# Matmuls on the identity left out of a transformer block's opening, and a fill of ones cut into eight pieces

## Chip, cores and metric

One Trainium2 chip, eight cores, each running the same program on its own share of the data. Two cores share one of the four batches: each takes every second token as its queries (1024 of 2048) and works with all 2048 tokens as keys. The time is device microseconds of the slowest core.

## What is computed

```python
xn = layernorm(x)                                   # x: 4 x 2048 x 256
q, k, v = heads(xn @ Wq + bq), heads(xn @ Wk + bk), heads(xn @ Wv + bv)   # 16 heads of 16
energy = einsum('bhqd,bhkd->bhqk', q, k) + bias_table[clip(i - j + N - 1)]
att = softmax(energy / (sqrt(256) * clip(temperature, 0.1, 10)))
attention = heads_joined(att @ v) @ Wp + bp
ffn = gelu(xn @ binarized(w1).T + b1) @ binarized(w2).T + b2
out = x + attention + ffn
```

## The kernel before

**One list orders everything.** The string ORDER holds one letter for every step of the kernel; the function that decodes it gives each letter its arguments in turn, and every engine walks the same list and takes the steps that are its own. So each engine's order is fixed in advance, and semaphores alone join the engines. SyncE issues every DMA, in the same order. The change leaves the list as it is.

**The opening** (about the first 40 us of the span) works on x in four chunks of 512 tokens, in the order 0, 2, 1, 3. For each chunk VectorE takes the statistics (`moments_of`, L983 and L986), ScalarE the root (L835), VectorE the reciprocal and the shift (`weigh`, L992 and L993); ScalarE then normalises four tiles of 128 tokens (L842), TensorE turns each of them by two transposes (`turn_x`, L559), ScalarE takes the high half of the turned chunk in f16 (`take_high`, L853, two halves), and VectorE the low half (`take_low`, L999, two halves). A weight matrix is scaled and split too: its largest magnitude is taken (L1024), multiplied into a diagonal (`w_diag`, L1030 for q and k, L1038 for v: a VectorE `tensor_scalar` on an f32 128x128 tile in SBUF), spread over the partitions by one TensorE matmul (`spread_bound`, L577) and inverted by a few 128x1 steps of VectorE (`inverse`, L1043 to L1048; `value_factors`, L1066 to L1073). ScalarE then makes the high half (L848) and VectorE the low half (L1080).

**The first projections** (`early_qk`, L591) are six items (k of chunk 0, q of chunk 0, k of chunks 2, 1, 3, q of chunk 1), counted here from 0 to 5. Each is six f16 matmuls of 512 columns in two halves of three; item 0 has its halves before and between the turns of the second chunk in the list, item 2 around those of the third. The result goes over ScalarE (`take_early`, L858), VectorE (`part_of`, L1007), GpSimd (`low_part`, L1305) and a DMA (L412, L413) to the stacks of which the maxima are made (L642 on TensorE, L1098 on VectorE). `take_early` of items 4 and 5 stands in ScalarE's order behind the signs and magnitudes of w1 (L920, L922).

**Then** come the projections of v (`values`, L619) mixed with the maxima, the first scores (L663) and exponentials (L887), and the product of the exponentials with V (`times_v`, L689), first at some 63 us. From there on the heads follow one another to the end.

**Matmuls on the identity.** Three places of TensorE's program multiply the f32 identity by itself and use nothing of the result: `warm` at L583 (8 matmuls at the start, 13 after `turn_bias`; both stay), one matmul ahead of each of the 16 tiles in `turn_x` (L556, WARM_TURN = 1), and two ahead of each of the six items in `early_qk` (L600, WARM_PROJECT = 2). Each matmul of this kind shows as two records in the trace. In `turn_x` it stands ahead of the wait for the tile, in `early_qk` ahead of the waits for the weights and for the chunk.

**The fill of ones.** `v_ones` holds V with 16 further columns for each head, all 1, by which the sums of the softmax are made. GpSimd fills them (`ones_beside_v`, L1283) with one memset of 4096 elements per partition, right behind the two memsets of the stacks (L1268). Behind it stand the clearing of `w_last` (L1272, L1274), then `factors` (L1390 to L1397, behind `inverse`), `scale_bias` (L1290) and `split_bias` (L1296 to L1298). TensorE waits for the fill only ahead of its first L689.

Of the kernel before, what the change touches and what calls it, by code (L numbers as in the profile page):

```python
# [23 lines left out]
HDIM = EMB // HEADS  # L24
# [13 lines left out]
QT = TOKENS // P  # L38
VCOLS = 32
# [39 lines left out]
EARLY = [("k", 0), ("q", 0), ("k", 2), ("k", 1), ("k", 3), ("q", 1)]  # L79
FIRST_OF = (0, 0, 1, 2, 3, 4)  # L80
WARMING, WARMING_AFTER = 8, 13
WARM_TURN, WARM_PROJECT = 1, 2
FIRST_LOADS = [2 * sum(1 + (EARLY[i][0] == "q") for i in range(len(EARLY)) if FIRST_OF[i] == f) for f in range(5)]

LATE = [("k", c) for c in range(CHUNKS)] + [("q", c) for c in range(QCHUNKS)]
# [150 lines left out]
def at_least(engine, sem, value):  # L236

    if value > 0:
        engine.wait_ge(sem, value)


def build(nc, x, wq, bq, wk, bk, wv, bv, wp, bp, tab, temperature, w1t, b1, w2t, b2, out):
    with ExitStack() as ctx:
        def sb(name, shape, dt=F32):
            return ctx.enter_context(nc.sbuf_tensor(name, shape, dt))

        def sem(name):
            return ctx.enter_context(nc.semaphore(name))
# [65 lines left out]
        v_ones = sb("v_ones", [P, QT, HEADS, VCOLS])  # L314
# [43 lines left out]
        ident_ok, consts_ok, v_ones_ok = sem("ident_ok"), sem("consts_ok"), sem("v_ones_ok")  # L358
# [42 lines left out]
        def head_round(h):  # L401
            return h // QCHUNKS, h % QCHUNKS
# [144 lines left out]
        def _(pe):  # L547
# [130 lines left out]
            def times_v(h, quad):  # L678

                n, _ = head_round(h)  # L680
                tiles = range(TILES * h + 4 * quad, TILES * h + 4 * quad + 4)
                pe.wait_ge(ring_taken, EXP_DONE[tiles[-1]])
                if h == quad == 0:
                    pe.wait_ge(v_ones_ok, 1)
                if quad == 0:
                    at_least(pe, att_copied, h)
                for g, tile in enumerate(tiles):
                    key_tile = OT * (tile % 2) + (tile % TILES) // 2
                    last = pe.matmul(ps[g * VCOLS:(g + 1) * VCOLS, ATT_BANK, :], v_ones[:, key_tile, n, :],  # L689
                                     exps[:, tile % RING, :], start=quad == 0, stop=quad == QUADS - 1)  # L690
                last.then_inc(pv_done, 1)
# [102 lines left out]
            for kind, args in STEPS:  # L794
# [5 lines left out]
                elif kind == "spread_bound":  # L800
                    spread_bound(*args)
                elif kind == "early_qk":
                    early_qk(*args)
                elif kind == "max":
                    max_unit(*args)
                elif kind == "exp":
                    scores(*args)
                elif kind == "pv":
                    times_v(*args)
                elif kind == "sum":  # L810
                    sum_att(*args)
                elif kind == "turn":
                    turn_peak(*args)
                elif kind == "v":
                    values(*args)
                elif kind == "late":
                    late_qk(*args)
                elif kind == "alpha":
                    alphas(*args)
                elif kind == "hidden":  # L820
                    hidden(*args)
                elif kind == "y":
                    ffn_out(*args)
                elif kind == "o_turn":
                    turn_o(*args)
                elif kind == "project":
                    project_o(*args)
                elif kind == "last_tile":
                    last_tile(*args)
# [398 lines left out]
        def _(pool):  # L1228
# [51 lines left out]
                                   ALU.mult).then_inc(w_last_ok, 1)  # L1280

            def ones_beside_v():
                pool.memset(v_ones[:, :, :, HDIM:VCOLS], 1.0).then_inc(v_ones_ok, 1)  # L1283
                pool.wait_ge(v_ones_ok, 1)

            near, rest = bias32[:, :, 0:VARIED], tab_in

# [112 lines left out]
            for kind, args in STEPS:  # L1400
                if kind == "low_early":
                    low_early(*args)
                elif kind == "factors":
                    factors()
                elif kind == "scale_bias":
                    scale_bias(*args)
                elif kind == "split_bias":
                    split_bias(*args)
                elif kind == "ones_beside_v":
                    ones_beside_v(*args)  # L1410
                    clear_last()
                elif kind == "peak":
                    split_peak(*args)
                elif kind == "att_split" and args[0] < ROUNDS - 1:
                    split_att(*args)
                elif kind == "magnitudes":
                    sum_magnitudes(*args)
                elif kind == "late" and args[-1] == 1:
                    parts_late(*args[:-1])
                elif kind == "alpha" and args[-1] == 3:  # L1420
                    widen_bv()
                elif kind == "scales":
                    scale_signs()
                    scale_last()
                elif kind == "split":
                    split_hidden(*args)
                elif kind == "base":
                    add_base(*args)
# [41 lines left out]
```

## Time and profile before

| | |
|---|---|
| median of 3 runs | 419.54 us (419.19 to 476.56) |
| the profiled execution's own time | 419.29 us |
| its span on the slowest core (core 1) | 417.5 us; the others 414.3 to 416.3 us |
| TensorE busy on core 1 | 401.8 us, 96% |
| VectorE, ScalarE, GpSimd busy | 374.6, 353.7, 197.7 us |

The profile is of one execution. Its span runs from the first to the last instruction of a core; the time of an execution is that of the slowest core and holds 1.79 us around that span here (419.29 less 417.5). The granted clock is the share of TensorE's full clock that its records show: 1.00 is 2.4 GHz, 0.50 is 1.2 GHz.

### The profile page before, as it was taken

The numbers are of one execution on the slowest core, as the hardware profiler recorded it, in microseconds if no ns is written. First come the engines' busy times: TensorE is split into PE (matmuls) and PEld (weight loads), VectorE is DVE, ScalarE is ACT, GpSimd is POOL, SyncE is SP. The second block draws the span as 40 slices with busy tenths as digits, with TensorE's granted clock in tenths as the row PEclk, the third lists the DMA queues.
The fourth block names the chain that finished last, engine by engine and source line by source line (L and its number), as shares of the span: only waits on it lengthen the run. The fifth ranks groups of instructions, "written<-read, shape, count | busy, mean of one in ns | idle before, by whom it ended". The sixth has DMA issues, their size and how long they took to land.

```text
span 417.5 us, 8797 instructions; the slowest of 8 cores (414.3 to 417.5 us)
## 1 busy us (share of the span) xinstructions
PE 401.8 (96%) x3159; PEld 150.2 (36%) x3159; DVE 374.6 (90%) x783; ACT 353.7 (85%) x390; POOL 197.7 (47%) x271
## 2 busy tenths in 40 slices
PE   6699999999999999999999999999999999999996
PEld 6565633323332323222343332222223232532363
DVE  5976989999999999999999999999999999898634
ACT  1678648899999999999977989999999989789870
POOL 8733613242957465634220269665355362274220
PEclk9799989999999999999999999999999999999999
DMA  7633153523032312132322040224222221300002
GB/s 195 196 73 100 37 116 66 111 40 80 0 79 57 86 27 70 40 102 42 80 44 75 4 115 3 55 64 81 40 54 80 40 79 22 99 2 16 2 2 100
DMA packets 22517, 26.91 MB, mean 64 GB/s; under 512 B 5270, under 2 KB 15194, under 8 KB 22474
## 3 DMA queue, kind: packets, MB, share of 16 engines
q1 hardware_dynamic: 22474, 26.35, 26.2%
q8 instruction: 25, 0.41, 0.4%
q14 instruction: 18, 0.15, 0.1%
HBM read 18.72 MB, written 1.20 MB: 48 GB/s over the span
## 4 chain that ended last, share of the span: by engine, by line
PE 82%; DVE 7%; ACT 5%; issue 3%; POOL 2%; DMA 1%; ACTq 0%; POOLq 0%; DVEq 0%
PE ps L689 27%; PE ps L642 19%; PE ps L663 13%; PE ps L591 4%; ACT exps L887 3%; PE ps L619 3%; DVE peaks L1098 2%; PE ps L673 2%; PE ps L758 2%; PE ps L778 2%; PE ps L759 2%; PE ps L701 1%; PE ps L742 1%; PE ps L556 1%; PE ps L743 1%
## 5 line engine op out<-in xcount | busy, mean ns | idle before, releaser
L1098 DVE TENSOR_REDUCE peaks<-ps 128x1 f32<-128x512 f32 x448 | 283.1, 684 | 13.6 <-PE ps L642 10.5
L887 ACT ACTIVATE exps<-ps,exp_scale 128x1024 f32<-128x1024 f32 x256 | 268.4, 1115 | 11.9 <-PE ps L663 9.6
L689 PE MATMUL ps<-exps,v_ones 128*32 128x512 f32 x1024 | 135.9, 604 | 0.1
L642 PE MATMUL ps<-k_stack,q_stack 48*128 48x512 f16 x512 | 135.2, 384 | 0.7 <-DVE peaks L1098 0.2
L663 PE MATMUL ps<-q_stack,k_stack 50*128 50x512 f16 x512 | 109.5, 382 | 1.7 <-ACT exps L887 1.2
L642 PEld LDWEIGHTS ps<-k_stack,q_stack 48*128 48x128 f16 x512 | 36.5, 93 | 110.3 <-DVE peaks L1098 82.4
L1352 POOL TENSOR_SCALAR peak_rest<-peak 128x4 f32<-128x4 f32 x32 | 7.1, 221 | 119.8 <-DVE peak L1103 89.0
L1095 DVE CUSTOM_DVE_ANT_0 ps<-ps,bias_max 128x512 f32<-128x512 f32 x64 | 42.8, 714 | 0.8 <-PE ps L642 0.5
L663 PEld LDWEIGHTS ps<-q_stack,k_stack 50*128 50x128 f16 x512 | 25.6, 93 | 45.7 <-ACT exps L887 33.4
L689 PEld LDWEIGHTS ps<-exps,v_ones 128*32 128x32 f32 x1024 | 20.5, 108 | 40.5 <-issue 38.0
L1239 POOL TENSOR_TENSOR early<-early,zero_col 128x512 f16<-128x512 f32 x16 | 16.6, 1040 | 21.6 <-DVE x_in L1123 12.4
L1239 POOL TENSOR_TENSOR odd_parts<-early,zero_col 128x512 f16<-128x512 f32 x15 | 15.6, 1040 | 13.2 <-ACT early L894 9.2
L894 ACT ACTIVATE early<-ps 128x512 f32<-128x512 f32 x31 | 18.6, 600 | 2.1 <-PE ps L689 1.5
L1362 POOL TENSOR_TENSOR early<-early,hid_inverse 128x512 f32<-128x512 f32 x16 | 16.6, 1039 | 6.6 <-ACT qk_val L939 6.6
L1325 POOL TENSOR_TENSOR early<-early 128x512 f16<-128x512 f32 x16 | 18.5, 1158 | 1.3
L1366 POOL TENSOR_TENSOR hid_parts<-early,hid_parts 128x512 f16<-128x512 f32 x16 | 18.6, 1160 | 0.6
L1325 POOL TENSOR_TENSOR odd_parts<-early,odd_parts 128x512 f16<-128x512 f32 x15 | 17.4, 1157 | 1.2
L673 PE MATMUL ps<-bias_exp,flip 64*128 64x128 f16 (+1 forms) x256 | 17.7, 242 | 0.0
L1305 POOL TENSOR_TENSOR k_part<-qk_val,k_part 128x512 f16<-128x512 f32 x8 | 9.4, 1171 | 16.9 <-DVE k_part L1007 12.0
L1239 POOL TENSOR_TENSOR hid_parts<-early,zero_col 128x512 f16<-128x512 f32 x16 | 16.6, 1038 | 0.8
L673 PEld LDWEIGHTS ps<-bias_exp,flip 64*128 64x128 f16 x256 | 13.4, 94 | 4.8
L758 PE MATMUL ps<-sign,hid_parts 128*128 128x256 bf16 x64 | 14.9, 275 | 0.0
(170 smaller groups left out, 449.3 us busy)
## 6 DMA issues: line engine op xcount, KB each, us to landing
bias_max<-bias_dram SPq DMA_DIRECT2D x16, 640.0 KB, 4.6
bias_exp<-bias_dram SPq DMA_DIRECT2D x32, 80.0 KB, 3.0
x_in<-in_x SPq DMA_DIRECT2D x4, 512.0 KB, 7.5
q_stack<-q_part SPq DMA_DIRECT2D x30, 64.0 KB, 2.4
k_stack<-k_part SPq DMA_DIRECT2D x30, 64.0 KB, 2.3
k_stack<-k_part SPq DMA_DIRECT2D x34, 32.0 KB, 2.0
q_stack<-q_part SPq DMA_DIRECT2D x34, 32.0 KB, 2.0
hid_parts<-in_w1t SPq DMA_DIRECT2D x1, 1024.0 KB, 11.2
```

Of the source, the lines that this page charges most:

```text
L642: pe.matmul(ps[:, max_slot(place), :], q_stack[rows, n % SLOTS, queries], k_stack[rows, n % SLOTS, pair * CHUNK:(pair + 1) * CHUNK], start ...
L663: last = pe.matmul(ps[:, bank + half, :], k_stack[rows, n % SLOTS, i * P:(i + 1) * P], q_stack[rows, n % SLOTS, c * CHUNK:(c + 1) * CHUNK] ...
L673: last = pe.matmul(ps[:, bank + half, 0:width], flip16[rows, at:at + P], bias_exp[rows, part, HALF * low + 2 * P - width:HALF * low + 2 * ...
L689: last = pe.matmul(ps[g * VCOLS:(g + 1) * VCOLS, ATT_BANK, :], v_ones[:, key_tile, n, :], exps[:, tile % RING, :], start=quad == 0, stop=q ...
L758: pe.matmul(dst, hid_high[:, m, cols], sign2[:, m, :], start=m == 0, stop=False)
L887: act.activation(exps[:, at:at + len(tiles), :], ps[:, bank:bank + len(tiles), :], ACT.Exp, scale=exp_scale[:, 0:1]).then_inc(ring_taken, 1)
L894: act.activation(att, ps[:, ATT_BANK, :], ACT.Copy).then_inc(att_copied, 1)
L1095: dve.tensor_tensor_reduce(out=src, in0=src, in1=near, scale=1.0, scalar=-3.0e38, op0=ALU.add, op1=ALU.max, accum_out=into).then_inc(unit_ ...
L1098: dve.tensor_reduce(into, src, AX.X, ALU.max).then_inc(unit_done, 1)
L1239: return pool.tensor_tensor(to, what, zero_col[:, 0:1].to_broadcast([P, what.shape[1]]), ALU.add)
L1325: pool.tensor_tensor(parts[:, 1, :], att, parts[:, 0, :], ALU.subtract).then_inc(att_split, 1)
L1366: pool.tensor_tensor(hid_low[:, m, :], val, hid_high[:, m, :], ALU.subtract).then_inc(hid_ok, 1)
```

## The change

Both counts of the inner identity matmuls go to 0, so L556 (16 matmuls) and L600 (12) vanish. The memset of the ones is cut along the tiles of V into eight, of 512 elements per partition each; GpSimd waits for each by its semaphore ahead of the next, and TensorE now waits for 8 counts instead of 1. The list of steps is unchanged.

```diff
-WARM_TURN, WARM_PROJECT = 1, 2
+WARM_TURN, WARM_PROJECT = 0, 0
...
                 if h == quad == 0:
-                    pe.wait_ge(v_ones_ok, 1)
+                    pe.wait_ge(v_ones_ok, QT // 2)
...
             def ones_beside_v():
-                pool.memset(v_ones[:, :, :, HDIM:VCOLS], 1.0).then_inc(v_ones_ok, 1)
-                pool.wait_ge(v_ones_ok, 1)
+                for t in range(0, QT, 2):
+                    pool.memset(v_ones[:, t:t + 2, :, HDIM:VCOLS], 1.0).then_inc(v_ones_ok, 1)
+                    pool.wait_ge(v_ones_ok, t // 2 + 1)
```

## Rows read from the trace of the kernel before

**Rows 1.** The spans view: each core's first-to-last instruction and mean granted clock

```profile
core 1: 417.5 us, clock 0.988
...
core 7: 414.3 us, clock 0.999
```

**Rows 2.** Timeline of PE, cores 0, 1, 7 (start us, us, what, count)

```profile
63.60 1.06 PE L689 MATMUL ps<-exps,v_ones 128*32 128x512 f32 x8
...
65.29 1.07 PE L689 MATMUL ps<-exps,v_ones 128*32 128x512 f32 x8
...
62.13 1.07 PE L689 MATMUL ps<-exps,v_ones 128*32 128x512 f32 x8
```

**Rows 3.** Timeline of DVE on core 4

```profile
9.23 2.85 DVE L1030 TENSOR_SCALAR exps<-ident,ends 128x128 f32<-128x128 f32 x1
...
13.44 1.40 DVE L983 BATCH_NORM_STATS2 stats<-x_in 128x6 f32<-128x256 f32 x4
...
20.38 0.67 DVE L1038 TENSOR_SCALAR exps<-ident,ends 128x128 f32<-128x128 f32 x1
...
21.17 1.05 DVE L993 SCALAR_TENSOR_TENSOR shift<-moments,rstd 128x4 f32<-128x4 f32 x1
22.14 1.27 DVE L999 SCALAR_TENSOR_TENSOR xt_low<-ps,xt_high 128x512 f16<-128x512 f32 x2
```

**Rows 4.** Timeline of POOL on core 4

```profile
8.49 3.52 POOL L1283 MEMSET v_ones<- 128x4096 f32 x1
12.06 0.32 POOL L1272 MEMSET w_last<- 128x257 f32 x1
...
18.79 1.51 POOL L1296 TENSOR_SCALAR exps<-exps 16x512 f32<-16x512 f32 x1
20.36 0.60 POOL L1297 CAST exps<-exps 16x512 f16<-16x512 f32 x1
21.05 1.15 POOL L1298 TENSOR_TENSOR exps<-exps 16x512 f16<-16x512 f32 x1
```

**Rows 5.** Timeline of PE on core 4 (in brackets: idle before, releaser)

```profile
5.89 5.13 PE L583 MATMUL ps<-ident 128*128 128x128 f32 x26
...
17.54 0.38 PE L591 MATMUL ps<-xt_high,w_high 128*128 128x512 f16 x1 [2.18 <-DVE xt_low L999]
...
28.51 0.38 PE L591 MATMUL ps<-xt_high,w_high 128*128 128x512 f16 x1 [0.90 <-DVE xt_low L999]
...
33.73 0.38 PE L591 MATMUL ps<-xt_high,w_high 128*128 128x512 f16 x1 [0.60 <-DVE xt_low L999]
33.94 0.38 PE L591 MATMUL ps<-xt_low,w_high 128*128 128x512 f16 x1
...
35.43 0.71 PE L600 MATMUL ps<-ident 128*128 128x128 f32 x4
```

**Rows 6.** Timeline of PE on core 1, the slowest

```profile
5.42 3.15 PE L583 MATMUL ps<-ident 128*128 128x128 f32 x26
...
18.81 0.63 PE L591 MATMUL ps<-xt_low,w_high 128*128 128x512 f16 x1
19.24 0.63 PE L591 MATMUL ps<-xt_high,w_low 128*128 128x512 f16 x1
```

**Rows 7.** Timeline of ACT on core 4

```profile
12.34 2.08 ACT L842 ACTIVATE early<-x_in,shift,rstd 128x256 f32<-128x256 f32 x4 [5.91 <-DVE shift L993]
...
36.39 0.67 ACT L858 ACTIVATE qk_val<-ps,bqk_col 128x512 f32<-128x512 f32 x1
```

**Rows 8.** The two lines of identity matmuls on core 4: ns min/median/max, span

```profile
L556 PE MATMUL ps<-ident x32: 272/275/377, 12.5 to 31.2; 128*128 128x128 f32 x32
...
L600 PE MATMUL ps<-ident x24: 273/275/377, 14.7 to 35.9; 128*128 128x128 f32 x24
```

**Rows 9.** Stretches of core 0: busy PE, PEld, DVE, ACT, POOL, PEclk, DMA, GB/s

```profile
58.00:60.00 2.00, 2.00 (x6) 0.39 (x5) 0.76 (x2) 0.60 (x1) 0.00 (x0) 0.50 0.95 251
```

**Rows 10.** The chain of waits on core 4, 39 to 44 us

```profile
39.45 4.05 DMA k_stack<-k_part
```

## The prediction

> **What bounds the kernel now.** I read the spans view first, then the timeline of TensorE at the start of its dense part, then the opening engine by engine. From the first product with V to the end every core takes the same time: 414.3 less 62.13 makes 352.2 us on core 7, and 417.5 less 65.29 makes 352.2; so the span is the moment of that first product plus 352.2 [rows 1, 2]. The change touches nothing behind that moment, so only the opening can move the time, at one for one. The 3.2 us between core 7 and core 1 are all from the opening [rows 1, 2].
>
> In the opening TensorE waits in gaps, and VectorE is what it waits for: before the first half of item 0 (2.18 us idle), before item 3 (0.90) and before item 4 (0.60), each time for the low half of a chunk [rows 6]. On VectorE one row stands out: the diagonal at L1030 takes 2.85 us, its sister L1038 on the same shape 0.67 [rows 3]. L1030 ends at 12.08, the memset of the ones at 12.01 [rows 3, 4]: it waits for GpSimd.
>
> **Part one, the fill in pieces.** A memset of 257 elements took 0.32 us and the one of 4096 3.52, so 0.83 ns an element; 512 elements are 0.53 us, with 0.06 us for the wait 0.59, and eight are 4.7 us instead of 3.5 [rows 4]. The fill ends at 13.2 instead of 12.0. Does VectorE get in between two pieces? L1038 says yes: it started at 20.38, just behind GpSimd's cast at 20.36, and ended at 21.05, when that cast (0.60) was over and GpSimd's next instruction had not begun [rows 3, 4]. So L1030, from 9.23, waits for the piece that runs, to 9.6, and ends at 9.7: 2.4 us earlier.
>
> That is not the gain. Next in line is the spreading matmul, and TensorE is still in the 13 identity matmuls at L583, which stay: on core 4 until 11.02 (5.89 and 5.13), on core 1 until 8.57 [rows 5, 6]. So the chain of the inverse starts at 11.05 on a core like 4 instead of 12.14 (1.1 us earlier), and at 9.8 on a core like 1 (2.3 earlier). ScalarE's four normalisations, from 12.34 for 2.08 us [rows 7], go with the shift at L993 and move more than that, so they are no bound.
>
> What is late next? VectorE runs without a gap from the statistics at 13.44 to the low half at 22.14 on core 4, so all of it moves by 1.1, and item 0 begins at 16.45 instead of 17.54 [rows 3, 5]. GpSimd does not move: the fill and the clearing of w_last end at some 13.9, about when `factors` starts now, so L1296 still runs from 18.8 or 19.0 to 20.5 [rows 4]. L1038 would come at 19.3 and is held by it until 20.5, ending at 20.6, 0.45 earlier than now. In exchange L993, held today for 1.05 us until 22.2 by L1298 [rows 3, 4], comes at 20.8, ahead of L1298. VectorE is ready for the low half of chunk two at 21.05 instead of 22.14. The first part is worth 1.1 us on such a core, if TensorE keeps up. Bounds: 0 (the holds on GpSimd eat it) and 2.4 (the whole of L1030's wait).
>
> By the Trainium skill, "SBUF — State Buffer", section "Who interferes with whom", the shared port pair is an exclusive lock for a whole instruction, and a VectorE instruction with two SBUF inputs meets a GpSimd one that reads SBUF. By that rule L993 could also be held by L1296, and the gain would fall to about nothing on a core where VectorE is 2 us early; on core 4 the order above escapes it.
>
> **Part two, the matmuls left out.** L556 has 32 records for 16 matmuls, L600 24 for 12 [rows 8]; each matmul is 0.22 us at 2.4 GHz (two records of 0.11) and 0.43 at 1.2 GHz. 28 of them are 6.2 us, but most stand in gaps or beside ScalarE:
> - Turns of chunks one and two: the tiles come from ScalarE every 0.52 us [rows 7], or the end is VectorE's. Nothing.
> - Turns of chunk three: 4 x 0.22 = 0.9 less on TensorE, but VectorE's next statistics hide most; 0.25 is left.
> - Turns of chunk four: they end with ScalarE's last tile; 0.35 is left.
> - L600 ahead of items 0 to 4: in gaps. Nothing.
> - L600 ahead of item 5, at 35.43: from item 4 on TensorE runs nearly without a gap, so 0.44 is gained.
>
> Sum with the clock at full: item 4 starts 1.1 + 0.25 + 0.35 less 0.3 (below) = 1.4 earlier, at 32.3 instead of 33.73 [rows 5]; behind item 5 it is 1.85. ScalarE's L858 for item 4 at 36.39 [rows 7] follows its own earlier start. On core 4 the load of a stack takes 4.05 us behind the load of w2 [rows 10]; both are issued behind the same steps and move along.
>
> **Part three, the clock.** The identity matmuls kept TensorE busy in the gaps. Without them the idle before item 0 grows from 2.18 us [rows 5] to 3.8 (turns over at 12.6, item 0 at 16.45), that before item 3 from 0.90 to some 2.1, that before item 4 from 0.60 to 1.8. On core 1, after its longer idle from 8.57 to 12.14, matmuls of item 0 stand 0.43 us apart, 1.2 GHz, where those of item 4 on core 4 stand 0.21 apart, 2.4 GHz [rows 5, 6]. So I expect 1.2 GHz on every core from item 0 through the turns of chunk two: 6 x 0.21 + 8 transposes x 0.11 = 2.15 us more, ending 20.7. ScalarE then has the high half at 21.35, and VectorE was ready at 21.05: 0.3 on the path (the term above). Behind that run of matmuls without a gap I take it back at 2.4 GHz, as core 1 is at its later items.
>
> A second stretch at 1.2 GHz, in the gap before item 3 or item 4, is likely on some core and not on all, since cores of one program differ today (mean clock 0.988 and 0.999) [rows 1]. Its price: six matmuls of item 3 (1.3) and the end of four turns (0.3) = 1.6, or 1.7 in the dense items. The nearest row: core 0 had one at 58 us [rows 9] and starts its products 1.47 later than core 7 [rows 2]. From both sides: 0 and two of them, 3.3.
>
> The Trainium skill, "TensorE: Matmul & The Clock Gate", section "Part 4: PE-mode transpose", says that transposes don't count as busy for the clock in the same way. If so, the turns, now bare, would no longer carry the clock, which speaks for the slower rival below. In this trace each turn has a plain matmul beside it, so no row here tells.
>
> **Sum.** The slowest core after the change is one that has the late stretch of core 0, or one more stretch in the opening. Core 0: 63.60 less 1.85 = 61.75; a core with a stretch in the opening, net of what waits hide, and with some of the late one: about 1.25 more, 63.0. Plus 352.2 is a span of 415.2, plus 1.79 around it 417.0 us, against 419.29 of that execution and a median of 419.54.
>
> **Rivals.**
> 1. The clock holds after item 0. For it: core 4 kept 2.4 GHz through 2.18 us of idle. Against it: the idle nearly doubles at three places and eight cores must all escape. 61.75 + 352.2 + 1.8 = 415.7; if the late stretch is missed as well, 414.3.
> 2. The gain gets lost on the way. VectorE is held by L1296 or waits for a chunk's load, which it now wants earlier; w2 and the stacks land no earlier [rows 10]. Also the case that VectorE gets no turn between pieces: then L1030 ends at 13.2, 1.2 later than now, and only the 0.44 and 0.6 of part two stand against it. For all: GpSimd's own order does not move. 418.4 to 420, middle 419.2.
> 3. Slower: the clock is at 1.2 GHz from item 2 until the maxima and projections of v pack TensorE at 38 us. 24 matmuls x 0.21 + 16 transposes x 0.11 = 6.8 us, of which some 2.1 lie in waits: 4.7. 61.75 + 4.7 + 352.2 + 1.8 = 420.4. It decides from the point where the extra on the path passes 3.5 us, some 16 matmuls. For it: the grown gaps. Against it: once matmuls follow one another the clock came back on every core.
>
> **How the numbers follow.** Forecast 0.50 (416.0 to 418.4), rival 1 0.16, rival 2 0.19, rival 3 0.15. The range leaves out a little at either end: 414.9 to 420.4. A measurement of this kernel can tell about 2% from no change, 8.4 us. Faster by that would want more than the opening holds: 0.01. Slower by that would need 1.2 GHz for the whole opening and more: 0.02. Within 2%: 0.97.
>
> **What the profile after would show.** L1030 ends at about 9.7 on most cores; item 0 starts at 16.5 or earlier, at 0.43 us a matmul; the idle before it is near 4 us; L1038 is held by L1296; item 4 starts at 32 to 34; first L689 at 60.3 to 63.5. Wrong would be: the first L689 later than 64.5, matmuls 0.43 apart beyond 30 us on most cores, L1030 ending behind 13, or a span that differs from the first L689 by other than 352.2.

## The result, and the profile after

The changed kernel takes 418.41 us (median; 416.2 at the lowest) against 419.52 before. The ratio of the two is 0.9961 with an interval of 0.9948 to 0.9975, which of 419.52 is 1.6 us (the two medians differ by 1.1): faster, clear of noise and well within 2%. Every ratio here leaves out the few executions in which the cores of a die ran at a clearly lower clock (440.49 us is one of them). Gains in us are the ratio's share of 419.52. The profiled execution took 419.52 us, the second longest of the 19 that are left, and shows the way it can go badly, not the median. Where the prediction cites rows 6 for TensorE's three waits, they stand in rows 5.

The spans view of the changed kernel, against [rows 1]:

```profile
core 0: 411.9 us, clock 0.992
core 1: 417.6 us, clock 0.975
core 2: 414.1 us, clock 0.981
core 3: 413.2 us, clock 0.996
core 4: 412.7 us, clock 0.991
core 5: 417.7 us, clock 0.975
core 6: 413.0 us, clock 0.995
core 7: 413.4 us, clock 0.991
```

Six cores are at 411.9 to 414.1, faster than any core before (414.3 at best). Two, 1 and 5, are at 417.6 and 417.7, with a mean clock of 0.975, and the slowest core is the time. Of the 19 executions three have a core at 0.975 (419.21, 419.52 and 419.74 us). In the seven from 418.0 to 418.8 us the slowest core shows 0.982 to 0.988 and a span of 416.2 to 417.0. TensorE's timeline on cores 0 and 5, at the first product with V, against [rows 2]:

```profile
59.49 1.06 PE L689 MATMUL ps<-exps,v_ones 128*32 128x512 f32 x8
...
65.47 1.07 PE L689 MATMUL ps<-exps,v_ones 128*32 128x512 f32 x8
```

417.7 less 65.47 is 352.2, and 411.9 less 59.49 is 352.4; over the eight cores it is 352.2 to 352.9 (352.2 to 352.7 before). So nearly everything is decided ahead of that moment, as before. Six microseconds lie between two cores that run the same program, and they are the case.

VectorE's timeline of core 5, against [rows 3]:

```profile
11.03 0.40 DVE L1030 TENSOR_SCALAR exps<-ident,ends 128x128 f32<-128x128 f32 x1
...
12.90 1.39 DVE L983 BATCH_NORM_STATS2 stats<-x_in 128x6 f32<-128x256 f32 x4
...
19.82 0.32 DVE L1038 TENSOR_SCALAR exps<-ident,ends 128x128 f32<-128x128 f32 x1
21.13 0.18 DVE L992 RECIPROCAL rstd<-std 128x4 f32<-128x4 f32 x1 [0.98 <-ACT std L835]
21.34 0.32 DVE L993 SCALAR_TENSOR_TENSOR shift<-moments,rstd 128x4 f32<-128x4 f32 x1
21.86 1.29 DVE L999 SCALAR_TENSOR_TENSOR xt_low<-ps,xt_high 128x512 f16<-128x512 f32 x2 [0.20 <-ACT xt_high L853]
```

and GpSimd's, against [rows 4]:

```profile
8.49 4.61 POOL L1284 MEMSET v_ones<- 128x512 f32 x8
13.16 0.31 POOL L1272 MEMSET w_last<- 128x257 f32 x1
...
19.46 1.51 POOL L1297 TENSOR_SCALAR exps<-exps 16x512 f32<-16x512 f32 x1
```

L1030 takes 0.40 us instead of 2.85 while the fill goes on around it (0.29 to 0.67 over the eight cores): VectorE does get in between two pieces. The fill takes 4.61 us in all, and what follows it on GpSimd starts 1.1 us later than before. L1038 took 0.32 at 19.82 although L1297, L1296 of before, had run since 19.46. It was not held, and on no core did it take more than 0.69 us. What VectorE then waits for is new: 0.98 us ahead of L992 for ScalarE's root, which stands in ScalarE's order behind the result of item 0.

TensorE on core 3, where L583 ran at 1.2 GHz:

```profile
6.26 5.16 PE L583 MATMUL ps<-ident 128*128 128x128 f32 x26
11.26 0.39 PE L577 MATMUL ps<-exps,all_ones 128*128 128x128 f32 x2
```

L577 starts as the last identity matmul ends, as it did not before. Now TensorE on core 5 in the projections, against [rows 5, 6]:

```profile
16.98 0.59 PE L591 MATMUL ps<-xt_high,w_high 128*128 128x512 f16 x1 [2.47 <-DVE xt_low L999]
17.36 0.63 PE L591 MATMUL ps<-xt_low,w_high 128*128 128x512 f16 x1
...
27.87 0.38 PE L591 MATMUL ps<-xt_high,w_high 128*128 128x512 f16 x1 [1.62 <-DVE xt_low L999]
...
32.16 1.45 PE L642 MATMUL ps<-k_stack,q_stack 48*128 48x512 f16 x3 [1.55 <-DMA q_stack<-q_part]
33.54 0.61 PE L591 MATMUL ps<-xt_high,w_high 128*128 128x512 f16 x1
33.94 0.63 PE L591 MATMUL ps<-xt_low,w_high 128*128 128x512 f16 x1
```

and on core 0:

```profile
26.21 0.38 PE L591 MATMUL ps<-xt_high,w_high 128*128 128x512 f16 x1 [1.80 <-DVE xt_low L999]
...
30.84 0.82 PE L642 MATMUL ps<-k_stack,q_stack 48*128 48x512 f16 x3 [1.89 <-DMA q_stack<-q_part]
31.59 0.39 PE L591 MATMUL ps<-xt_high,w_high 128*128 128x512 f16 x1
31.82 0.38 PE L591 MATMUL ps<-xt_low,w_high 128*128 128x512 f16 x1
```

Item 0 starts at 0.38 to 0.43 us a matmul on core 5 (1.2 GHz), item 3 is at 2.4 GHz on both cores. Then both cores stand idle ahead of the first maxima, L642: 1.55 us and 1.89 us, for a load of q's stack that was in time before. The gap opened because the turns ahead of it, now without their identity matmuls, are over sooner (experiment 3 puts them back, and it closes). Behind that idle, the same matmuls of item 4 are 0.40 to 0.43 us apart on core 5 and 0.22 on core 0. The stretches view of core 5 (busy PE, PEld, DVE, ACT, POOL; then PEclk, the DMA share and GB/s) gives the granted clock around it and once more near the end of the opening:

```profile
30.00:32.00 2.00, 0.56 (x4) 0.20 (x2) 1.23 (x3) 2.00 (x5) 1.01 (x2) 1.00 0.11 26
...
34.00:36.00 2.00, 2.00 (x6) 0.55 (x4) 0.68 (x2) 1.39 (x1) 0.00 (x0) 0.50 0.04 10
...
60.00:62.00 2.00, 2.00 (x7) 0.42 (x6) 0.76 (x2) 0.49 (x1) 0.00 (x0) 0.50 0.48 181
```

The chain of waits on core 5 names the new wait:

```profile
24.57 1.29 POOL k_part L1306
...
29.23 2.88 DMA q_stack<-q_part
...
32.16 1.45 PE ps L642 x3
33.61 2.68 PE ps L591 x6
...
36.82 2.51 PE ps L591 x6
```

Part of k goes over GpSimd, SyncE issues the loads of the stacks one behind the other, and the one that TensorE waits for lands 2.88 us after its issue, at 32.11. Then two items at half the clock stand in the chain with 2.68 and 2.51 us, where six matmuls 0.215 apart are 1.3.

**Where the time went**, core 5 against core 0 of the same execution: item 0 starts 1.67 later (16.98 against 15.31), since a weight landed later on core 5 (VectorE waits 0.93 us for in_wq, and L1030 begins at 11.03 against 9.55). Item 4 starts 1.95 later: the wait ahead of the maxima is 0.34 shorter, but the three maxima at 1.2 GHz take 0.63 more. From item 4 to the first product it is 31.93 against 27.90, 4.03 more: 2.60 of it up to the first matmul of the values (L619 at 39.80 against 35.25), nearly all of which are the twelve matmuls of items 4 and 5 at 0.213 us each. The rest, 1.43, is the stretch at 1.2 GHz near 60 us. Two other pairs give it the same price: core 0 against core 7 before, 1.47 [rows 2, 9], and core 7 of this execution, which had only such a stretch (54.5 to 57.9 us) and takes 29.35 us from item 4 to the first product, 1.45 more than core 0.

### The profile page after: what moved, and what is told of

Same layout as the page of the kernel before. It is cut to its first block, busy times and chain, and to the rows that moved or that the text cites. A ratio compares the mean times of both kernels' runs of the same rounds, so it can differ in the third digit from the quotient of the medians.

```text
span 417.6 us, 8694 instructions; the slowest of 8 cores (411.9 to 417.7 us)
## 1 busy us (share of the span) xinstructions
PE 400.6 (96%) x3103; PEld 143.1 (34%) x3103; DVE 371.6 (89%) x783; ACT 354.1 (85%) x390; POOL 198.8 (48%) x278
## 4 chain that ended last, share of the span: by engine, by line
PE 79%; DVE 6%; ACT 6%; issue 3%; POOL 2%; DMA 2%; SPq 1%; ACTq 0%; DVEq 0%; POOLq 0%
PE ps L689 27%; PE ps L642 19%; PE ps L663 13%; PE ps L591 4%; ACT exps L887 3%; PE ps L619 3%; PE ps L673 2%; PE ps L758 2%; DVE peaks L1098 2%; PE ps L778 2%; PE ps L759 2%; PE ps L701 1%; PE ps L742 1%; DMA x_in<-in_x 1%; PE ps L743 1%
## 5 line engine op out<-in xcount | busy, mean ns | idle before, releaser
L642 PE MATMUL ps<-k_stack,q_stack 48*128 48x512 f16 x512 | 135.9, 386 | 2.6 <-DMA q_stack<-q_part 1.9
L689 PE MATMUL ps<-exps,v_ones 128*32 128x512 f32 x1024 | 135.9, 604 | 0.1
L663 PE MATMUL ps<-q_stack,k_stack 50*128 50x512 f16 x512 | 109.4, 382 | 1.8 <-ACT exps L887 1.3
L642 PEld LDWEIGHTS ps<-k_stack,q_stack 48*128 48x128 f16 x512 | 36.6, 93 | 112.9 <-DVE peaks L1098 81.8
L663 PEld LDWEIGHTS ps<-q_stack,k_stack 50*128 50x128 f16 x512 | 25.6, 93 | 46.1 <-ACT exps L887 34.1
L689 PEld LDWEIGHTS ps<-exps,v_ones 128*32 128x32 f32 x1024 | 20.5, 108 | 40.6 <-issue 38.4
L1306 POOL TENSOR_TENSOR k_part<-qk_val,k_part 128x512 f16<-128x512 f32 x8 | 9.4, 1170 | 15.7 <-DVE k_part L1007 10.8
```

What stands on the lines that cost most here:

```text
L642: pe.matmul(ps[:, max_slot(place), :], q_stack[rows, n % SLOTS, queries], k_stack[rows, n % SLOTS, pair * CHUNK:(pair + 1) * CHUNK], start ...
L663: last = pe.matmul(ps[:, bank + half, :], k_stack[rows, n % SLOTS, i * P:(i + 1) * P], q_stack[rows, n % SLOTS, c * CHUNK:(c + 1) * CHUNK] ...
```

## The experiments

All ratios are to the kernel before on the same chip. Experiments 1 to 4 ran on one chip and 5 to 8 on another, and the changed kernel itself was not timed again beside them, so kernels are compared through their ratios. Each profile is of one execution.

**1. The fill in pieces alone.**

```diff
-WARM_TURN, WARM_PROJECT = 0, 0
+WARM_TURN, WARM_PROJECT = 1, 2
```

> The fill in eight pieces alone; the 28 identity matmuls of L556 and L600 are back. Theory A (VectorE's wait for the fill was on the path, and the identity matmuls hold the clock): L1030 takes 0.3 to 0.6 us, all cores reach the first product with V 1 to 2 us earlier than before (before: 62.1 to 65.3), no core is at 1.2 GHz around item 4, time 417.5 to 418.3, as good as or better than the whole change. Theory B (the fill does nothing for the slowest core, the whole gain is the matmuls left out): 419.2 to 419.8, as before.

417.65 us, 0.9947 (0.9928 to 0.9966), runs from 417.3 to 418.5. L1030 took 0.29 to 0.71; the first product is at 61.59 to 63.31 on all eight cores, item 4 at 2.4 GHz everywhere. Theory B fell. The fill alone is worth 2.2 us, and the kernel is steady. Item 4 starts 1.0 us earlier on core 0 than before (32.76 against 33.73) but 1.8 and 2.0 earlier on cores 1 and 5 (33.61 and 33.46 against 35.43 and 35.46), which were late before: the cores that set the time gain the most.

**2. The matmuls left out alone.**

```diff
-WARM_TURN, WARM_PROJECT = 1, 2
+WARM_TURN, WARM_PROJECT = 0, 0
```

(on the kernel before)

> The identity matmuls of L556 and L600 left out alone; the fill is one memset again. Theory A: L1030 ends at 12.1 again; TensorE's idle before items 0, 3 and 4 grows as in the changed kernel, some cores stand at 1.2 GHz in items 4 and 5 and reach the first product with V at 65 us or later, while lucky cores gain 1 us: time 419 to 421, not faster than before. Theory B: 417.8 to 418.6, the whole gain.

418.11 us, 0.9965 (0.9943 to 0.9987), runs from 416.63 to 420.67. Theory A's number missed, and theory B's came: it is faster. The intervals of this kernel, of experiment 1's and of the change overlap, so neither part alone can be told from the whole. Its profile is of the lowest run, with all cores at 2.4 GHz in items 3 to 5, though they idle 1.41 to 1.92 us ahead of the first maxima, and the first product at 61.0 to 62.6. VectorE's timeline of core 6 shows the fill's wait back:

```profile
9.30 2.81 DVE L1030 TENSOR_SCALAR exps<-ident,ends 128x128 f32<-128x128 f32 x1
```

So the missing matmuls gain 1.5 us by themselves over all runs. The spread is 4 us, against 1.2 in experiment 1. Each of the four runs above 420 has one core with a span of 418.4 to 418.9 at a mean clock of 0.975 or 0.976, as cores 1 and 5 have in the profile of the change; in the other eight runs no core is below 0.983. Where those cores lost the clock no profile shows. The two parts together should give 3.7 us if they added up; the change gives 1.6.

**3. The turns' matmuls back.**

```diff
-WARM_TURN, WARM_PROJECT = 0, 0
+WARM_TURN, WARM_PROJECT = 1, 0
```

> The changed kernel with the 16 identity matmuls of the turns (L556) back, those of the projections (L600) still out. Theory A: the idle of near 2 us before item 4 stays without matmuls, so items 4 and 5 at 1.2 GHz still happen on some cores (first product at 65 us); the turns of chunk four end 0.3 to 0.9 later. 418 to 419.5, no better than the changed kernel. If the turns' matmuls are what holds the clock: no core at 1.2 GHz behind 30 us and 417 to 417.8.

417.38 us, 0.9939 (0.9918 to 0.9960). Theory A missed: the median is in the second theory's range, no core has item 4 or 5 at 1.2 GHz (two have the late stretch, cores 2 and 5), and the idle ahead of the first maxima is gone (0 to 0.23 us on the eight cores, 0.23 to 2.16 in the change), since the turns are over later. The interval overlaps that of the change, so the turns' matmuls neither gain nor cost anything that can be told here. In the profiled run (419.17) core 2 is the slowest, with its first product at 65.11 and a long stretch at 1.2 GHz near 57 us.

**4. The projections' matmuls back.**

```diff
-WARM_TURN, WARM_PROJECT = 0, 0
+WARM_TURN, WARM_PROJECT = 0, 2
```

> The changed kernel with the 12 identity matmuls of the projections (L600) back, those of the turns (L556) still out. Theory A (L600 stands in the gaps before items 3 and 4 and shortens them by 0.44 us each; the cores that fall to 1.2 GHz around item 4 become fewer or none): 416.3 to 417.6, better than the changed kernel, with the 0.44 us ahead of item 5 as its price. If only the idle's length under 2 us decides and 0.44 us is too little: 418 to 419 with the same two clusters of cores.

415.86 us, 0.9909 (0.9888 to 0.9930), the lowest ratio here, better than the change by intervals that don't meet. Twelve matmuls whose result nobody uses save 2.2 us. Against experiment 1, which differs by the turns' 16 matmuls, it is 1.8 us faster, and its longest run (417.11) is shorter than any run there. Item 4 is at 2.4 GHz on all cores, the idle ahead of the first maxima 0 to 1.01 us. The spans view and the stretch of core 3 say what sets the time in the profiled execution (416.91 us):

```profile
core 2: 412.6 us, clock 0.996
core 3: 415.1 us, clock 0.985
```

```profile
58.00:60.00 2.00, 2.00 (x6) 0.39 (x5) 1.44 (x4) 0.82 (x2) 0.62 (x3) 0.50 0.47 72
```

Core 3 starts item 4 at 31.45, core 2 at 31.55, and yet its first product is at 62.84 against 60.02: 2.8 us for the stretch at 1.2 GHz alone, which lies between 54 and 62 us.

**5. The change, with its one gap filled.**

```diff
+WARM_MAXIMA = 6
...
                 elif kind == "max":
+                    if args[1] == 0:
+                        at_least(pe, prep_taken, 2)
+                        for _ in range(WARM_MAXIMA):
+                            pe.matmul(ps[:, PREP_BANKS[4 % 3], 0:P], ident[:, :], ident[:, :], start=True, stop=True)
                     max_unit(*args)
```

> The changed kernel with 6 identity matmuls (1.3 us) put ahead of the first maximum (the first L642), where TensorE stands idle for 1.4 to 2.2 us until the stacks of q land. Theory A (on the cores that set the time the clock falls over this one gap, and items 4 and 5 then run 0.43 us apart): no core has items 4 and 5 at 1.2 GHz, item 4 starts where it does now, the slowest core's first product is at 62 to 62.5 instead of 65.5, ratio to before 0.990 to 0.993. Theory B (the fall comes from the sparse opening as a whole and not from this gap): the two clusters of cores stay, ratio 0.995 to 0.997 as for the change.

416.3 us, 0.9910 (0.9889 to 0.9931). Theory A's ratio came. Core 1, TensorE's timeline (the lines of the kernel have moved by one; L809 is the filling):

```profile
29.16 1.50 PE L809 MATMUL ps<-ident 128*128 128x128 f32 x12
30.97 0.82 PE L643 MATMUL ps<-k_stack,q_stack 48*128 48x512 f16 x3 [0.31 <-DMA q_stack<-q_part]
31.72 0.39 PE L592 MATMUL ps<-xt_high,w_high 128*128 128x512 f16 x1
31.95 0.38 PE L592 MATMUL ps<-xt_low,w_high 128*128 128x512 f16 x1
```

1.5 us of matmuls stand in the gap, 0.31 is left of the wait, and item 4 is at 0.22 us a matmul. On all eight cores 0 to 0.45 us of the wait is left and items 4 and 5 are at 2.4 GHz. The clock was not safe everywhere: core 2 was at 1.2 GHz from 29 to 32.5 us, behind an idle of 2.31 us ahead of item 3, and is the slowest core. The first product comes at 58.7 to 62.4. Six matmuls in this one gap give back 2.1 us against the change (0.9910 against 0.9961). The whole gain of 3.8 us is about the sum of what experiments 1 and 2 gave apart (3.7), but experiment 2 has the same gap and its own runs at 420, so that match is not a proof that nothing else is lost.

The three kernels that close or fill this gap, each in its own way (experiments 3, 4 and 5), have 18 runs among them without a core below 0.981. The two that leave it open have such cores, down to 0.975: 3 of 19 runs of the change and 4 of 12 of experiment 2. (The kernel before goes down to 0.977, in 2 of 27.)

**6. Transposes in place of matmuls.** In experiment 4's kernel:

```diff
-                        pe.matmul(ps[:, PREP_BANKS[i % 3], 0:P], ident[:, :], ident[:, :], start=True, stop=True)
+                        for _ in range(2):
+                            pe.transpose(ps[:, PREP_BANKS[i % 3], 0:P], ident[:, :], ident[:, :])
```

> The kernel with the projections' identity matmuls kept, each of the 12 replaced by two transposes of the identity, which take TensorE the same 0.22 us. If transposes don't hold the clock as matmuls do: the kernel behaves as the changed kernel, with cores at 1.2 GHz in items 3 to 5 and a ratio of 0.994 to 0.997. If they count alike: 0.990 to 0.992, as with the matmuls.

416.71 us, 0.9926 (0.9897 to 0.9955). The interval holds both answers. In the profile (of the lowest run, 415.58) no core is at 1.2 GHz in items 3 to 5; core 0 has the late stretch, from 54.9 to 58.3 us. But in the run of 418.54 us core 3 shows a mean clock of 0.977, lower than any core in experiment 4. So whether transposes count alike stays open.

**7. Five matmuls fewer at L583.** In experiment 4's kernel:

```diff
-WARMING, WARMING_AFTER = 8, 13
+WARMING, WARMING_AFTER = 8, 8
```

> The kernel with the projections' identity matmuls kept and 8 instead of 13 matmuls at L583 behind the turned biases. Theory A (with the fill in pieces, L583 is what the spreading matmul waits for on cores where it runs at 1.2 GHz until 11 us): L577 starts at 9.7 to 10.9 on every core instead of up to 11.3, item 0 up to 1 us earlier on those, while the slowest core, whose weight landed late, gains little: ratio 0.988 to 0.991. Rival (those five matmuls bring the clock up in time for the turns, and without them items 0 and the turns run at 1.2 GHz everywhere): 0.991 to 0.994.

415.93 us, 0.9909 (0.9888 to 0.9931): nothing gained or lost that can be told. Core 0 of the profiled execution shows where the start was lost again:

```profile
6.25 3.76 PE L583 MATMUL ps<-ident 128*128 128x128 f32 x16
10.35 0.53 PE L577 MATMUL ps<-exps,all_ones 128*128 128x128 f32 x2 [0.33 <-DVE exps L1030]
...
27.40 0.50 PE L591 MATMUL ps<-xt_high,w_high 128*128 128x512 f16 x1 [2.78 <-DVE xt_low L999]
27.70 0.63 PE L591 MATMUL ps<-xt_low,w_high 128*128 128x512 f16 x1
28.12 0.63 PE L591 MATMUL ps<-xt_high,w_low 128*128 128x512 f16 x1
```

```profile
21.75 1.21 POOL L1299 TENSOR_TENSOR exps<-exps 16x512 f16<-16x512 f32 x1
22.92 1.15 POOL L1306 TENSOR_TENSOR k_part<-qk_val,k_part 128x512 f16<-128x512 f32 x1
...
22.09 2.27 DVE L1007 CAST q_part<-qk_val 128x512 f16<-128x512 f32 x1
```

L577 starts at 10.35 and item 0 at 15.76, but item 3 runs at 0.43 us a matmul, on three of eight cores (0, 1 and 3), behind an idle of 2.78 us. On these three VectorE's cast of q's part (L1007) takes 2.25 to 2.27 us instead of 0.43 (core 0 of experiment 4): it started earlier, while L1299 ran on GpSimd, and ended 0.29 us behind L1306. It reads as a hold by GpSimd, as at L1030, and it lengthens the gap behind which the clock fell.

**8. Matmuls in the gaps alone.** Experiment 4's two ahead of items 0 to 3, none ahead of 4 and 5, and experiment 5's six:

```diff
-                    for _ in range(WARM_PROJECT):
+                    for _ in range(WARM_PROJECT if i < 4 else 0):
```

> Identity matmuls only where TensorE stands idle: two ahead of items 0 to 3, six ahead of the first maximum, none ahead of items 4 and 5, none in the turns. Theory A: the 0.44 us ahead of item 5 is saved and the clock holds over every gap: first product at 59 to 61.5 on all cores (a late stretch at 1.2 GHz near 58 us still costs 1.5 on some), ratio 0.987 to 0.990, the fastest kernel. Theory B (the matmuls ahead of items 4 and 5 are needed too): 0.991 to 0.994.

416.42 us, 0.9910 (0.9883 to 0.9936). No better than 4 or 5: theory A's number missed by a little, the median lies at the lower end of theory B's, and the interval doesn't part the theories. All cores hold 2.4 GHz from item 2 through item 5; seven have the first product at 58.6 to 61.4, but core 7 at 63.26, again with a stretch at 1.2 GHz, between 55 and 62 us. The 0.44 us ahead of item 5 can't be seen behind it.

## Why the prediction was right, and where it wasn't

The sign and the bound were right: the span is the first product plus 352.2 (to 352.9), the fill's wait was on the path, and the clock took part of the gain back. 417.0 was forecast and 418.4 measured, 1.6 us of gain for 2.3; that is inside the whole range (414.9 to 420.4) and at the very edge of the forecast's own part of it (416.0 to 418.4). One of the prediction's own signs of being wrong came: the first L689 stood later than 64.5 on cores 1 and 5 of the profiled execution (65.23 and 65.47). That the number is near is in part luck: what the two parts give was set too low, and so was what the clock takes back. By its steps:

- **L1030 gets in between pieces:** forecast end 9.7, measured 0.29 to 0.67 us of duration and an end at 9.7 on the earliest core and at 11.4 on core 5, where a weight had landed late. Right. The fill was to take 4.7 us and took 4.61.
- **L583 late next:** right on core 3, where L577 waits for the last of it, and on cores 4, 6 and 7; on cores 0, 1, 2 and 5 L583 was over by 9.2, and L1030 was the bound. Taking five matmuls out (experiment 7) gained nothing.
- **The fill is worth 1.1:** right for a core like 0 (1.0 in experiment 1), too small for the time. The prediction had worked out 2.3 us of earlier start for a core like 1, but its sum starts from core 0 at 63.60 and not from the slowest, core 1 at 65.29, and has no term for the weight that lands late on some cores. Alone the fill gave 2.2 us.
- **L1038 held by GpSimd, and GpSimd does not move:** both wrong. L1038 took 0.32 us during L1297 on core 5, and L1297 began at 19.62 on core 4, where L1296 had begun at 18.79. VectorE waited 0.98 us for ScalarE's root behind item 0 instead, so the low half of chunk two came at 21.86 on core 5 (21.16 on core 1), near the 21.35 that another route had given. The Trainium skill's rule of an exclusive lock ("SBUF — State Buffer", "Who interferes with whom") is borne out by L1030 in the kernel before, which ended 0.07 us behind the memset; by that rule L1038 should have waited too, and in this trace it did not.
- **The inner matmuls:** 0.25, 0.35 and 0.44, in sum 1.04, were forecast for what they free. Alone they gave 1.5 us (experiment 2), with what the clock took back already taken off. Too low.
- **1.2 GHz from item 0:** right on every core in some part of item 0 and the turns behind it, with an idle before item 0 of 2.35 to 3.54 us instead of 3.8.
- **One more stretch on some core:** the place was named as the gap ahead of item 3 or item 4. Core 4 had one at item 3 (26.6 to 30.0 us) and was still among the early ones (first product at 60.51). The costly one, on cores 1 and 5, began as TensorE left the gap ahead of the first maxima, which the prediction did not have: it let the loads of the stacks move along with the rest, and TensorE came to the maxima 1.35 to 2.16 us ahead of q's on seven cores. Its size was too small as well: the term was 1.7 for the dense items, netted to 1.25; it measured 2.6 for items 4 and 5, and 0.6 more in the maxima.
- **A core with either stretch:** the sum let the slowest core have the late stretch in full or an early one with only some of it. Cores 1 and 5 had both, 1.43 and 2.6. This is what made the 419.52 of the profiled execution. Only three of 19 runs have a core at their clock of 0.975, so it did not make the median; which stretches the slowest core had in the runs near 418.4 no profile shows.
- **Rival 1**, the clock holds, is near what experiments 4 and 5 made: 415.9 and 416.3, where 415.7 was worked out. **Rival 3** came in part and on two cores: 2.4 GHz was lost at items 4 and 5, not from item 2 on. Behind that rival stood the Trainium skill's "TensorE: Matmul & The Clock Gate", "Part 4: PE-mode transpose", by which transposes don't count as busy for the clock in the same way. The turns of chunk three (L559 on core 5 at 24.21, eight transposes in 1.39 us) were followed by matmuls at 2.4 GHz, but with matmuls on both sides that tells little, and experiment 6 doesn't decide it.

**Open:** in the fastest kernels the late stretch, between 54 and 62 us, costs up to 2.8 us on one core. Filling the wait around the first exponential was not tried; nor was the fill in one piece together with the filled gap, which would show what the pieces are worth once the clock holds.

## What to carry over

A matmul whose result nobody needs is cheap where TensorE idles and dear where it is dense, so weigh each place by itself: of three kinds here, the projections' were worth more than they cost, and the turns' cost 1.8 us beside them (experiment 1 against 4) but nothing that could be told without them (experiment 3), where they closed the gap that had opened. The 13 at L583 could be cut by five without a change that could be told. When a wait upstream is shortened, look at what the engine reaches early, here a load issued behind a slower chain, and at the clock behind that new idle. Read all cores, and the spans and clocks of all runs: a time set by the slowest of eight is set by the least lucky one, one profile shows one draw of it, and two gains that each hold alone can fail together.

## What was not expected

Two cores of one execution differ by 6.0 us in an opening of 60 (59.49 and 65.47), on the same program. An idle of 1.89 us left core 0 at 2.4 GHz and one of 1.55 us was followed by 1.2 GHz on core 5. And between 54 and 62 us core 3 of experiment 4 was at 1.2 GHz, behind the same waits as core 2 (0.28 and 0.56 us ahead of L663), which kept its clock: 2.8 us between two cores that had been level.
